# Decoder stack on 8 cores: one ring of four score banks, norm scales and shifts loaded as rows, a new order of steps

**Profiler page.** One profiled execution on the slowest core, in us unless ns is written; L12 is line 12 of the kernel. 1 busy time (PEld: TensorE's weight loads), 2 busy tenths in 40 slices (PEclk: granted clock), 3 DMA queues, 4 the chain that ended last, 5 costly groups with the idle time before them and its releaser, 6 DMA issues.

```text
span 272.9 us, 3950 instructions; the slowest of 8 cores (265.2 to 272.9 us)
## 1 busy us (share of the span) xinstructions
PE 239.4 (88%) x1488; PEld 160.4 (59%) x1488; DVE 148.8 (55%) x304; ACT 92.3 (34%) x181; POOL 75.4 (28%) x130
## 2 busy tenths in 40 slices
PE   5849960899999999865999999989999999999995
PEld 2424530555568888633546656667655556588974
DVE  6429610687463271762687871456898875743101
ACT  4500530235544040321103346651133566623220
POOL 8032329344995839630000000030300000212000
PEclk9968985699999999987899999999999999999999
DMA  7684487053050040057610000023503000000101
GB/s 157 187 217 120 79 237 269 1 164 104 17 183 0 0 156 0 0 191 193 195 41 0 6 2 5 5 71 123 161 0 121 2 5 4 0 2 0 41 0 38
DMA packets 13699, 21.13 MB, mean 77 GB/s; under 512 B 3612, under 2 KB 8668, under 8 KB 13424
## 3 DMA queue, kind: packets, MB, share of 16 engines
q1 hardware_dynamic: 9568, 9.39, 11.8%
q0 software_dynamic: 2096, 9.11, 10.7%
q10 hardware_dynamic: 2016, 2.37, 3.3%
HBM read 10.45 MB, written 0.52 MB: 40 GB/s over the span
## 4 chain that ended last, share of the span: by engine, by line
PE 61%; DVE 14%; DMA 11%; ACT 5%; SPq 3%; issue 3%; POOLq 0%; ACTq 0%; POOL 0%; DVEq 0%
PE dense_ps L1234 10%; PE dense_ps L1066 10%; PE exp_ps L1112 9%; PE max_ps L1107 8%; PE pv_ps L1255 7%; DMA q_stack<-qT 7%; DVE m_tok L967 6%; PE dense_ps L1119 5%; PE dense_ps L1215 4%; PE exp_ps L1098 3%; DMA q_stack<-nmT 3%; PE max_ps L1098 3%; SPq L652 2%; DMA probs<-in_ctxT 2%; ACT probs L886 2%
## 5 line engine op out<-in xcount | busy, mean ns | idle before, releaser
L967 DVE TENSOR_REDUCE m_tok<-max_ps 128x2 f32<-128x512 f32 x96 | 62.6, 689 | 30.2 <-PE max_ps L1107 29.2
L886 ACT ACTIVATE probs<-exp_ps 128x512 f32<-128x512 f32 x96 | 52.5, 594 | 53.6 <-PE exp_ps L1112 52.5
L1107 PE MATMUL max_ps<-k_stack,q_stack 128*128 128x512 f32 x96 | 50.2, 554 | 12.4 <-DMA q_stack<-qT 11.7
L1119 PE MATMUL dense_ps<-warm_in 128*128 128x512 bf16 x166 | 55.0, 414 | 2.8 <-DVE warm_in L892 1.0
L1112 PE MATMUL exp_ps<-q_stack,k_stack 128*128 128x256 f32 x192 | 45.2, 340 | 3.3 <-DMA q_stack<-nmT 2.3
L1112 PEld LDWEIGHTS exp_ps<-q_stack,k_stack 128*128 128x128 f32 x192 | 32.6, 195 | 13.1 <-ACT probs L886 7.1
L779 POOL TENSOR_SCALAR vare<-mv 128x2 f32<-128x2 f32 x10 | 2.2, 219 | 127.6 <-DVE mv L1028 127.6
L1107 PEld LDWEIGHTS max_ps<-k_stack,q_stack 128*128 128x128 f32 x96 | 19.3, 207 | 25.0 <-issue 12.9
L1013 DVE TENSOR_TENSOR y<-dense_ps,res 128x512 f32<-128x512 f32 x10 | 6.9, 691 | 42.5 <-PE dense_ps L1234 23.9
L1234 PE MATMUL dense_ps<-ff_w,hid 128*128 128x256 f32 x128 | 28.4, 380 | 0.7 <-ACT hid L874 0.7
L1119 PEld LDWEIGHTS dense_ps<-warm_in 128*128 128x128 bf16 x166 | 14.7, 103 | 23.3 <-issue 11.1
(11 more groups left out here) (90 smaller groups left out, 258.6 us busy)
## 6 DMA issues: line engine op xcount, KB each, us to landing
q_stack<-qT SPq DMA_DIRECT2D x14, 256.0 KB, 2.9
k_stack<-kT SPq DMA_DIRECT2D x24, 128.0 KB, 2.4
ff_w<-in_ff POOLq DMA_DIRECT2D x4, 512.0 KB, 7.2
ff_w<-in_ff POOLq DMA_DIRECT2D x2, 1024.0 KB, 7.8
ff_w<-in_qkv POOLq DMA_DIRECT2D x2, 768.0 KB, 5.4
k_stack<-ctxT ACTq DMA_DIRECT2D x8, 128.0 KB, 2.8
row<-in_rows POOLq DMA_DIRECT2D x2, 512.0 KB, 5.8
q_stack<-qT ACTq DMA_DIRECT2D x4, 256.0 KB, 5.2
```

The lines of the kernel that those rows point to most:

```text
L886: nc.scalar.activation(probs[:, use % 2, 2 * kt + k::4], exp_ps[:, BANK[step]], ACT.Exp, scale=HD ** -0.5).then_inc(probs_ready.sem, 1)
L967: nc.vector.tensor_reduce(m_tok[:, s, hs, t, j::HSLOTS], max_ps[:, BANK[step]], AX.X, ALU.max).then_inc(max_taken.sem, 1)
L1107: return nc.tensor.matmul(bank_, q_stack[:, s, slot, P * t:P * t + P], k_stack[:, s, slot], start=(l != 1), stop=True)
L1119: nc.tensor.matmul(into.rearrange("p a (b q) -> p (a b) q", q=P), warm_in[:, 0], warm_in[:].to_broadcast([P, 4, P]), start=True, stop=True)
```

**Timings so far.**

| | before |
|---|---|
| median of 3 runs | 274.34 us (274.28 to 275.41) |
| profiled execution, time | 274.71 us |
| profiled execution, span of the slowest core | 272.9 us |
| TensorE (PE) busy | 239.4 us, 88% |
| VectorE (DVE) busy | 148.8 us, 55% |
| ScalarE (ACT) busy | 92.3 us, 34% |
| GpSimd (POOL) busy | 75.4 us, 28% |
| 40 to 60 us: PE busy, POOL busy, granted clock | 12.46 us, 12.56 us, 0.68 |
| 120 to 140 us: PE busy, POOL busy, granted clock | 15.82 us, 0.56 us, 0.83 |
| PE waits: exp_ps for ScalarE's exponentials, total | 0.9 us, 4 times |
| PE waits: max_ps for VectorE's maxima, total | 0.5 us, 2 times |

**Task.**

```python
# layer 0: attention of x (queries) over ctx (keys, values), 16 heads of 16 features, no causal mask
v = value.reshape(B, -1, 16, 16) @ wv; k = key.reshape(...) @ wk; q = query.reshape(...) @ wq
scores = where(mask == 0, -1e20, einsum('bqhd,bkhd->bhqk', q, k))
attn = softmax(scores / sqrt(256))
x = layernorm(einsum('bhqk,bkhd->bqhd', attn, v) @ w_out + b_out + query, g1, beta1)
x = layernorm(relu(x @ w_ff1 + b_ff1) @ w_ff2 + b_ff2 + x, g2, beta2)
# layer 1: masked self-attention, cross-attention over ctx, feed-forward
h = layernorm(x, ln1_g, ln1_b); x = x + mha(h, h, h, ..., tgt_mask)
h = layernorm(x, ln2_g, ln2_b); x = x + mha(h, ctx, ctx, ...)
h = layernorm(x, ln3_g, ln3_b); x = x + relu(h @ ff_w1 + ff_b1) @ ff_w2 + ff_b2
```

**Patch.**

- max_ps and exp_ps, two banks each with a ring of its own, become score_ps with four banks and one ring. Before it writes a bank, a score product waits for whichever step last used it, a maximum or an exponential.
- The 16 rows of scales and shifts are loaded as rows into an SBUF tile of their own by ScalarE's queue at the start, turned by a TensorE transpose into a dense bank, and copied to gain by ScalarE. The SyncE transfer is gone.
- BONUS gets an offset for nearly every step name and lane in place of one for each kind and phase; a few costs change. So the order of steps, and the number of filling matmuls, are computed anew.

```diff
--- before.py
+++ after.py
@@ -70,20 +70,21 @@
 PIECES = {"ff1": FF // PIECE, "qkv": 3 * FT * E // PIECE}
 SPLIT_OF = {n: f"qkv{n[1]}" for n in QKV}
 
-PSUM_MAX, PSUM_EXP = 2, 2
+PSUM_SCORES = 4
 
 
 WARM_US, WARM_SHARE, WARM_MOST, WARM_FIRST = 0.22, 0.55, 40, 7
 PV_BANKS = 2
+PROBS_BANKS = 2
 
 
 COSTS = {
     "split": [("gpsimd", 1.3)], "load": [("gpsimd", 0.6), ("wire", 1.5), ("dma", 1.0), ("wire", 1.0)],
-    "fold": [("tensor", 1.75), ("wire", 0.2), ("scalar", 0.6)],
+    "fold": [("tensor", 1.0), ("wire", 0.2), ("scalar", 0.6)],
     "m1": [("vector", 2.4), ("tensor", 0.55), ("wire", 0.2), ("scalar", 0.6)],
     "mk": [("vector", 1.2)], "fill": [("scalar", 1.95)],
     "ct": [("scalar", 0.6), ("vector", 0.7)],
-    "th": [("tensor", 0.45), ("wire", 0.2), ("scalar", 0.85), ("vector", 1.05)],
+    "th": [("tensor", 0.5), ("wire", 0.2), ("scalar", 0.85), ("vector", 1.05)],
     "q": [("tensor", 1.42), ("wire", 0.2), ("scalar", 0.85), ("vector", 0.9)],
     "k": [("tensor", 1.42), ("wire", 0.2), ("scalar", 0.85), ("vector", 0.9)],
     "v": [("tensor", 1.42), ("wire", 0.2), ("vector", 0.78)],
@@ -93,13 +94,13 @@
     "nm": [("tensor", 0.32), ("wire", 0.2), ("scalar", 0.38), ("sync", 0.6), ("wire", 2.0)],
     "exp": [("tensor", 0.23), ("wire", 0.2), ("scalar", 0.5)],
     "pv": [("tensor", 0.98), ("wire", 0.2)], "oc": [("vector", 1.95)],
-    "o": [("tensor", 1.8), ("wire", 0.2), ("vector", 0.65)],
+    "o": [("tensor", 1.9), ("wire", 0.2), ("vector", 0.65)],
     "stq": [("sync", 1.85), ("wire", 2.3)], "stk": [("sync", 3.7), ("wire", 2.3)],
     "rows": [("sync", 1.8), ("wire", 2.0)],
     "ls": [("vector", 1.15)], "lr": [("gpsimd", 1.1)], "lz": [("vector", 0.9)], "ln": [("vector", 0.62)],
     "rs": [("gpsimd", 1.5)],
-    "ff1": [("tensor", 1.42), ("wire", 0.2), ("scalar", 0.85)], "ff2": [("tensor", 7.0), ("wire", 0.2), ("vector", 0.65)],
-    "store": [("sync", 0.65), ("wire", 2.0)], "turns": [("sync", 0.6), ("wire", 8.0)]}
+    "ff1": [("tensor", 1.5), ("wire", 0.2), ("scalar", 0.85)], "ff2": [("tensor", 7.0), ("wire", 0.2), ("vector", 0.65)],
+    "store": [("sync", 0.65), ("wire", 2.0)], "turns": [("tensor", 0.25), ("wire", 0.2), ("scalar", 0.25)]}
 
 
 HELD = [(("ff1",), ("ff2",)), (("q",), ("stq",)), (("k",), ("stk",))]
@@ -114,12 +115,48 @@
          "rows2": ("split", "qkv1", 0, 5),
          "ff1_10": ("split", "qkv2", 0, 5), "ff1_11": ("split", "qkv2", 0, 5), "ff2_1": ("split", "ff1_11", 0, 3)}
 
-BONUS = {(0, 0): 56, (0, 1): 284, (1, 0): -266, (1, 1): 478, (2, 0): 239, (2, 1): 89, (3, 0): 282, (3, 1): 339,
-         (4, 0): -72, (4, 1): -54, 'ct': 327, 'exp': -64, 'ff1': 44, 'ff2': 39, 'fill': -588, 'fold': -45, 'k': -65,
-         'ln': 304, 'load': -151, 'lr': -518, 'ls': 282, 'lz': -111, 'm1': -472, 'max': 10, 'ng': 59, 'nm': -419,
-         'o': 925, 'oc': 212, 'pv': -112, 'q': 172, 'rows': 49, 'rs': 65, 'rx': -347, 'split': -84, 'stk': -5,
-         'stq': 56, 'th': -100, 'v': -67, 'v0': -276}
-BANKS = {"dense": 2, "max": PSUM_MAX, "exp": PSUM_EXP}
+BONUS = {('ct', 0, 0): -18, ('ct', 0, 1): -43, ('ctx0', 0): -184, ('ctx1', 0): -277, ('exp', 0, 0): 268,
...
+         (4, 0): -165, (4, 1): -2, 'ct': 186, 'exp': -1411, 'ff1': -115, 'ff2': 88, 'fill': 24, 'fold': -94, 'k': 50,
+         'load': 11, 'lr': -72, 'ls': -3, 'lz': -83, 'm1': -30, 'max': -782, 'mk': -102, 'ng': 48, 'nm': -51,
+         'o': 2500, 'oc': -318, 'pv': -774, 'q': -981, 'rows': 183, 'rs': -1, 'rx': -23, 'split': -183, 'stk': -45,
+         'store': -184, 'stq': -196, 'th': 30, 'turns': -29, 'v': 52, 'v0': 123}
+BANKS = {"dense": 2, "score": PSUM_SCORES}
 HOP = 0.1
 NM_AT = 3
 
@@ -165,7 +202,7 @@
     if kind == "m1":
         return [("load", "mask1", 0)]
     if kind == "turns":
-        return [("nm", 0, 0, 1)]
+        return [("q", 0, 0)]
     if kind == "th":
         return [("ln", TURNED[l], s), ("turns", 0, 0)]
     if kind == "q":
@@ -210,11 +247,15 @@
 
 def is_dense(x):
 
-    return x[0] in ("fold", "m1", "q", "k", "v", "nm", "o", "th", "ff1", "ff2")
+    return x[0] in ("turns", "fold", "m1", "q", "k", "v", "nm", "o", "th", "ff1", "ff2")
 
 
 def is_score(x):
     return x[0] in ("max", "exp")
+
+
+def ring_of(x):
+    return "dense" if is_dense(x) else "score" if is_score(x) else x[0]
 
 
 def opens_group(x):
@@ -267,9 +308,6 @@
     stream_of = {x: n for n, steps in enumerate(streams) for x in steps}
     pending = {x for steps in streams for x in steps}
     tail = tails(streams)
-
-    def ring_of(x):
-        return "dense" if is_dense(x) else x[0]
 
     def gap(x, engine, ready, us):
 
@@ -296,10 +334,10 @@
                 if owner.get(n, x[2]) != x[2]:
                     return None
                 ready.append(freed.get(n, 0.0))
-        if opens_group(x) and len(groups) >= 2:
-            if ("pv", *groups[-2]) in pending:
+        if opens_group(x) and len(groups) >= PROBS_BANKS:
+            if ("pv", *groups[-PROBS_BANKS]) in pending:
                 return None
-            ready.append(done["pv", *groups[-2]])
+            ready.append(done["pv", *groups[-PROBS_BANKS]])
         if opens_turn(x) and len(turns) >= PV_BANKS:
             if ("oc", *turns[-PV_BANKS]) in pending:
                 return None
@@ -420,8 +458,7 @@
 TURNS = {(x[1], x[2], x[3] // 2): n for n, x in enumerate(filter(opens_turn, STEPS))}
 
 BANK, BEFORE = {}, {}
-for ring, used in (("dense", list(filter(is_dense, STEPS))),
-                   *((kind, [x for x in STEPS if x[0] == kind]) for kind in ("max", "exp"))):
+for ring, used in (("dense", list(filter(is_dense, STEPS))), ("score", list(filter(is_score, STEPS)))):
     BANK.update({x: n % BANKS[ring] for n, x in enumerate(used)})
     BEFORE.update(zip(used[BANKS[ring]:], used))
 
@@ -468,8 +505,7 @@
 
 
         dense_ps = ps("dense_ps", [P, 2, 2, S])
-        max_ps = ps("max_ps", [P, PSUM_MAX, 2, S])
-        exp_ps = ps("exp_ps", [P, PSUM_EXP, 2, S])
+        score_ps = ps("score_ps", [P, PSUM_SCORES, 2, S])
         pv_ps = ps("pv_ps", [P, PV_BANKS, 2, S])
 
 
@@ -519,6 +555,7 @@
         rstd = sb("rstd", [P, LANES, TT])
         vare = sb("vare", [P, LANES, TT])
         minus_half = sb("minus_half", [P, TT])
+        turns = sb("turns", [2 * len(TURNED) * FT, P])
         stage = ff2_w[:, 1].rearrange("p k e -> p (k e)")
 
         x_tok, ctx_tok = y, hx
@@ -707,10 +744,6 @@
                                              ).then_inc(k_rows_set[s].sem, 16)
                     elif kind in ("stq", "stk"):
                         fill_stack(sp, step, (1,) if step[:2] in (("stk", 0), ("stq", 1)) else (0, 1))
-                    elif kind == "turns":
-                        with nc.allow_non_contiguous_dma(reason="the gains and shifts of four norms, once, by feature"):
-                            sp.dma_start(gain[:].rearrange("p k n f -> p (k n f)"),
-                                         dram["turns"].rearrange("(n p) -> p n", p=P)).then_inc(landed["turns"], 16)
                     elif kind == "store":
                         sp.wait_ge(evac(("ff2", 1, s)).sem, evac(("ff2", 1, s)).after(("ff2", 1, s)))
                         sp.dma_start(out[s], y[:, s]).then_inc(stored.sem, 16)
@@ -805,6 +838,7 @@
             def _(act):
                 act.dma_start(col[:], dram["cols"]).then_inc(landed["cols"], 16)
                 act.dma_start(xT(0), dram["xT"][0]).then_inc(landed["xT0"], 16)
+                act.dma_start(turns[:], dram["turns"].rearrange("(n p) -> n p", p=P)).then_inc(landed["turns"], 16)
 
                 def fill(stack, c, s):
 
@@ -826,6 +860,10 @@
                         fill(q_stack, C_QS, s)
                     elif kind in ("stq", "stk"):
                         fill_stack(act, step, (0,))
+                    elif kind == "turns":
+                        act.wait_ge(dense_full.sem, dense_full.after(step))
+                        nc.scalar.activation(gain[:].rearrange("p k n f -> p (k n f)"), d[:, 0, 0:turns.shape[0]], ACT.Copy
+                                             ).then_inc(ev, 2)
                     elif kind == "fold":
                         act.wait_ge(dense_full.sem, dense_full.after(step))
                         nc.scalar.activation(o_w[:, 0], d, ACT.Copy).then_inc(ev, 2)
@@ -860,7 +898,7 @@
                         nc.scalar.activation(nmT[:, s, step[3]], d.rearrange("p a q -> p (a q)")[0:16, 0:S], ACT.Copy
                                              ).then_inc(ev, 2)
                     elif kind == "th":
-                        wait_input("act", act, "turns")
+                        act.wait_ge(evac(("turns", 0, 0)).sem, evac(("turns", 0, 0)).after(("turns", 0, 0)))
                         act.wait_ge(dense_full.sem, dense_full.after(step))
                         for f in range(FT):
                             last = nc.scalar.activation(turned[:, s, f], d[:, f], ACT.Identity,
@@ -884,7 +922,7 @@
                             before = ("pv", *list(PROBS)[use - 2])
```

(32 more changed lines are left out.)

**Predicted.** TensorE was taken to bound the kernel, busy 239.4 of 272.9 us. From 274.3 us, less 8.0 for the load, plus 2 for GpSimd, less 1 for the order: 267.3 us, range 260.5 to 273.5 us.

**Effect.** The edit saved 7.6% of the run time.

The change makes the kernel faster: 254.04 us median (253.05 to 256.3) against 274.31 us before, ratio 0.924 with a 95% interval of 0.918 to 0.930. The profiled execution took 254.99 us and its slowest core spans 251.7 us.

A forecast was written before the change was run, and what follows sets the result against it.

The forecast's parts named there:

- the price of the ring and of the order: Score banks over the whole kernel: freer bank use worth at most 1.4 us, not summed; new order given 1 us.
- a thin stretch of 120 to 140 us: There a stack of queries takes 7.38 us at clock 0.83; new order shortens it by 1 us, error of several.
- The load: At 31 to 48 us: row loading lands negative maxima and stacked queries 4.4 and 3.6 us sooner, 8.0 us at most.
- gave back 2: At 40 to 60 us: 2 us taken off the gain, since GpSimd's weight loads and splits may end the next wait.
- The strongest way to the other side: Shared ring ties exponentials to maxima, new order stalls TensorE once per group, ending at 277 us; chance of slower 0.11.
- a little clock that would come back: At 40 to 60 us, granted clock 0.68: a little clock returns once the wait shrinks; no size given.

**Why the prediction had the right side and less than half the gain.**

**The main cause.** The measured gain of 20.3 us comes from an order of steps that uses four shared score banks: the banks let TensorE write up to five maxima or seven exponentials in a row, and the order does so (21 of its 44 groups of maxima have three or more; before, no group has more than two). Neither half gives it. The new order with two banks for maxima and two for exponentials took 288.3 us, 24.7 us of it waits for score banks. The ring of four in the old order took 270.1 us, against 272.8 us for the kernel before. With offsets searched equally long for each, an order for two rings of two took 264.7 us and an order for one ring of four 254.4 us, both with the load by rows: of 18.4 us that the second gains on the kernel before, some 10.3 us need the ring, and some 8.1 us come from load and finer offsets together. The share without the ring is made in the first stage: in the profiled cores the first output projection of layer 0 starts at 67.1 us in the kernel before, at 56.5 us with two rings and an order of their own, and at 56.4 us in the new kernel. The ring's share comes behind that: the three spans are 272.9, 262.7 and 251.7 us.

**The step that failed: the price of the ring and of the order.** The prediction bounded the ring by 1.4 us, since TensorE waited 0.9 us for exponentials and 0.5 us for maxima in the trace before, put nothing for it into its sum, and gave the new order 1 us, on a thin stretch of 120 to 140 us. It priced the two apart. Alone, the ring is indeed worth little (270.1 us against 272.8 us), but ring and order together are worth 10.3 us more than an order planned for two rings. The old order had been planned around banks of two: it never put three maxima in a row, and had 166 fillers of 55.0 us in its gaps. The timeline of the kernel before, in the maxima of layer 1 (a score product follows each L1098, the matmul with its mask):

```profile
134.52 1.30 DVE L967 TENSOR_REDUCE m_tok<-max_ps 128x2 f32<-128x512 f32 x2
...
135.27 0.39 PE L1098 MATMUL max_ps<-bias_qk,ident_bf 128*128 128x512 bf16 x1
...
135.88 0.39 PE L1098 MATMUL max_ps<-bias_qk,ident_bf 128*128 128x512 bf16 x1
...
136.34 0.60 PE L1119 MATMUL dense_ps<-warm_in 128*128 128x512 bf16 x2
136.52 1.28 DVE L967 TENSOR_REDUCE m_tok<-max_ps 128x2 f32<-128x512 f32 x2
...
137.26 0.39 PE L1098 MATMUL max_ps<-bias_qk,ident_bf 128*128 128x512 bf16 x1 [0.32 <-DVE m_tok L967]
...
137.85 0.39 PE L1098 MATMUL max_ps<-bias_qk,ident_bf 128*128 128x512 bf16 x1
...
138.32 0.60 PE L1119 MATMUL dense_ps<-warm_in 128*128 128x512 bf16 x2
```

Two maxima, two fillers, a wait: the limit stands there mostly as fillers. VectorE is busy for 3.93 of the 4 us from 135 to 139 us and sets this pace; with two banks TensorE can't put more maxima in ahead of it and then go on to other work. The table of waits even leaves some of it out. The product at 135.88 us starts right behind the reduction that ended at 135.82 us, 0.61 us behind the one before it, where 0.46 us is enough with a free bank; no wait is listed for it. After the change the fillers are 40.4 us, and VectorE's idle time ahead of the maxima is 18.1 us in place of 30.2 us. The 14.6 us fewer of fillers and 5.5 us less of TensorE's idle time are 20.1 of the 21.2 us between the two profiled spans. The fillers were not themselves the brake: with the same 121 of them the new order on two rings took 288.3 us.

The Trainium skill says in "Perfetto Trace Analysis", "Identifying Performance Opportunities", that the same gap repeating on an engine that should be saturated can mean that SBUF or PSUM has no room for the next tile. The traces agree, with a twist: in the run with an order of its own on two rings the repeated gap between pairs of maxima is up to 0.33 us of waiting behind 0.61 us of fillers, so the gap had been filled in and the busy share (90% there) hid it. Both banks were full there because VectorE was behind: it was busy for 4.85 of 5 us.

**The load: the right transfer, by another way, and too large.** The prediction took 8.0 us off for two transfers, the negative maxima of 7.33 us and a stack of queries of 6.52 us, that would each land in 2.9 us, and gave back 2, so 6 us net. With the 4-byte pieces gone and nothing else changed the kernel took 269.1 us against 273.2 us, about 4 us. Neither transfer became fast: the stack still needed 8.45 us to land and the negative maxima 6.8 us, and even the gains in pieces of 64 bytes needed 7.7 us. What changed is when the stacks were issued. The issue directly behind the 4-byte pieces fell from 7.25 us to 0.61 us, and the last stack landed at 41.97 us in place of 48.24 us. So the two transfers were slow for another reason, and 2.9 us, the median of the stacks of queries over the whole kernel, was the wrong price for this moment. GpSimd starts its large loads at the same events, but no run took those away, so that they slow it is argued and not shown. In the new order the load is worth nothing that can be measured (287.5 us with the old one, 288.3 us with the rows, both on two rings), since the second lane's queries are sent ahead of it; with the ring of four this was not measured.

The Trainium skill says in "DMA: Bandwidth & Descriptors", "Rules for kernel authors", that a last dimension that isn't contiguous becomes one descriptor per element. The count of packets agrees: 9568 on SyncE's queue with 2048 pieces of 4 bytes and 7648 with 128 pieces of 64 bytes, 1920 fewer.

**The early second lane: part of the gain, not seen.** With its queries computed 8 maxima earlier and sent ahead of the gains, in the otherwise old order, the kernel took 268.7 us, about 4.5 us less. The wait of 7.34 us on the stack of queries went, and the negative maxima, 7.71 us to land, stayed on the chain. The early start removes part of the same stretch as the load did; the two were not run together, and their gains can't be added.

**The strongest way to the other side** was that the shared ring would tie exponentials to maxima and stall TensorE. It did not: in the new kernel the waits of matmuls for a score bank that the profile lists are 0.2 us in all.

**The clock: its share is open.** The prediction named a little clock that would come back and gave it no term. In the profiled cores the granted clock from 40 to 60 us is 0.68 before and 1.00 after, from 20 to 40 us 0.93 and 0.83, from 120 to 140 us 0.83 and 1.00, and over the span 0.950 and 0.964. No run holds the clock fixed, so what of the gain is shorter waiting and what is clock was not parted.

**What stays open.** The order for two rings is one that a search found, so another or a longer search, or another start, might find a shorter one; for four banks two orders, of different offsets, took 254.0 and 254.4 us. How the 8.1 us divide between load and offsets when both rings have two banks was not measured apart. The times within the kernel come from one profiled core each.

**What to carry to other kernels.**

In a kernel whose order is planned against a limit (banks, buffers, slots), the waits of its profile do not price the limit: the plan has already moved around it. Look instead at filler work, at idle time of the engine that should be fed (30.2 us ahead of the maxima here), and at whether the units ever follow each other closer than the limit allows. These are signs and no prices: 18.1 and 9.6 us of that idle time went with 254.0 and 254.4 us. And test buffers and order together: here each alone was 270 and 288 us, and both 254 us.

A pool of four banks shared by two users was worth 10.3 us more here than two halves, once the order was planned for it. That this is so because their bursts come at different times is argued and not shown. To price a transfer, take the landing times of its own stretch, not the median of the run.

**What the runs showed of the hardware.**

A SyncE transfer of 2048 pieces of 4 bytes took only 0.67 us to issue, but the issue directly behind it took 7.25 us, and 8.64 us in the run with the ring alone; behind 128 pieces of 64 bytes it took 0.61 us. So this load of 8 KB held up its queue longer than a stack of 256 KB, behind which the next issue took 0.63 us. TensorE put out masked score products 0.46 us apart at a granted clock of 1.00, while VectorE reduced one in 0.69 us; it did so only where banks were free.
